# A graph layer over a dense 8192 x 8192 matrix: finer loads for the last twelve row tiles, other early requests in the first rounds

**Trace summary.** One profiled execution on the slowest core, in us unless ns is written; L12 is line 12 of the kernel. 1 busy time (PEld: TensorE's weight loads), 2 busy tenths in 40 slices (PEclk: granted clock), 3 DMA queues, 4 the chain that ended last, 5 costly groups with the idle time before them and its releaser, 6 DMA issues.

```text
span 639.0 us, 7220 instructions
## 1 busy us (share of the span) xinstructions
PE 555.6 (87%) x2112; PEld 380.4 (60%) x2112; DVE 606.8 (95%) x810; ACT 141.1 (22%) x409; POOL 14.5 (2%) x14
## 2 busy tenths in 40 slices
PE   0689999999988899888998888889888899999996
PEld 0566666666655566565666656566555666666664
DVE  7989999999999899898998989899898999999998
ACT  3442212221221122121221221221211221222121
POOL 0070000000000000000000000000000000000000
PEclk9799999999999999999998999989999999999999
DMA  9999999999999999999999999999999999999998
GB/s 371 443 409 406 438 443 429 437 431 416 449 434 419 443 420 433 447 437 425 434 438 425 438 437 426 437 418 441 437 429 431 420 441 439 415 426 428 432 425 324
DMA packets 11845, 272.68 MB, mean 427 GB/s; under 512 B 1472, under 2 KB 1600, under 8 KB 3776
## 3 DMA queue, kind: packets, MB, share of 16 engines
q1 hardware_dynamic: 11120, 271.78, 99.1%
q10 hardware_dynamic: 720, 0.85, 0.4%
HBM read 270.53 MB, written 2.10 MB: 427 GB/s over the span
## 4 chain that ended last, share of the span: by engine, by line
PE 39%; DMA 36%; DVE 17%; issue 6%; DVEq 1%; ACT 0%; SPq 0%
PE gram L335 38%; DMA adj_rows<-adj 36%; DVE adj_rows L282 14%; PE gram L347 1%; DVE total L228 1%; DVEq L282 1%; DVE h L229 1%; DVE squares L234 1%; DMA base<-x 1%; DVE h L251 0%; ACT hT L411 0%; DVE hilo L261 0%; DVEq L291 0%; DVE hilo L260 0%; SPq L140 0%
## 5 line engine op out<-in xcount | busy, mean ns | idle before, releaser
L282 DVE SCALAR_TENSOR_TENSOR adj_rows<-adj_rows,gram 128x1536 f32<-128x1536 f32 (+1 forms) x384 | 577.2, 1573 | 24.5 <-PE gram L335 14.4
L335 PE MATMUL gram<-hT,weights 128*128 128x512 f32 x2048 | 544.7, 410 | 56.1 <-DVE adj_rows L282 53.1
L335 PEld LDWEIGHTS gram<-hT,weights 128*128 128x128 f32 x2048 | 370.6, 190 | 229.0 <-DVE adj_rows L282 157.5
L415 ACT CAST weights<-hT 128x128 fp32r (+1 forms) x64 | 27.5, 430 | 344.6 <-PE gram L335 330.7
L447 ACT ACTIVATE unread<-partial 128x6 f32 (+1 forms) x63 | 13.1, 208 | 113.2 <-DVE adj_rows L282 113.1
L282 DVE DVE_READ_ACCUMULATOR adj_rows<-adj_rows,gram (+1 forms) x384 | 32.1, 83 | 0.0
L347 PE MATMUL gram<-ident,hilo 128*128 128x128 f32 x64 | 11.8, 350 | 22.0 <-DVE hilo L261 21.4
L417 ACT CAST weights<-hT 64x128 fp32r (+1 forms) x64 | 28.4, 444 | 0.7
L416 ACT CAST weights<-hT 64x128 fp32r (+1 forms) x64 | 28.4, 444 | 0.7
L347 PEld LDWEIGHTS gram<-ident,hilo 128*128 128x128 f32 x64 | 9.8, 182 | 24.0 <-issue 19.0
L451 ACT ACTIVATE base<-base,outer (+1 forms) x63 | 22.0, 349 | 7.2
(11 more groups left out here) (19 smaller groups left out, 6.2 us busy)
## 6 DMA issues: line engine op xcount, KB each, us to landing
adj_rows<-adj SPq DMA_DIRECT2D x22, 6144.0 KB, 24.8
adj_rows<-adj SPq DMA_DIRECT2D x21, 4096.0 KB, 25.1
adj_rows<-adj SPq DMA_DIRECT2D x18, 2048.0 KB, 25.4
out<-base SPq DMA_DIRECT2D x1, 1792.0 KB, 31.1
adj_rows<-adj SPq DMA_DIRECT2D x1, 1536.0 KB, 26.2
adj_rows<-adj SPq DMA_DIRECT2D x1, 1280.0 KB, 28.9
base<-x SPq DMA_DIRECT2D x3, 256.0 KB, 3.9
base<-x ACTq DMA_DIRECT2D x3, 256.0 KB, 4.2
```

The source lines that it names most:

```text
L282: return nc.vector.scalar_tensor_tensor(out=a, in0=a, scalar=-R_CONST, in1=products, op0=ALU.mult, op1=ALU.mult, accum_out=accum)
L335: ins = nc.tensor.matmul(out_j, weights[:, k % 2, s, :], hT[:, c + j:c + j + BANK], start=(s == 0), stop=(s == 1))
L415: nc.scalar.copy(weights[:, r % 2, 0, :], rows[:, b, r, :])
```

**Old kernel.**

| | before |
|---|---|
| time, median of 3 runs (lowest to highest) | 640.08 us (639.33 to 640.75) |
| the profiled execution's own time, and its span | 640.86 us, 639.0 us |
| VectorE busy | 606.8 us (95%) |
| TensorE matmul busy | 555.6 us (87%) |
| DMA queue that carries `adj` | 271.78 MB, 99.1% of 16 engines' span |
| all DMA | 272.68 MB, mean 427 GB/s |
| granted TensorE clock, mean | 0.984 |

**Reference program.**

```python
def _L0_gnn_ref(t, x, A):
    Ax = A @ x
    outer = R_CONST * jnp.sum(x * Ax, axis=1, keepdims=True)   # R_CONST = 0.01
    return F_CONST - B_CONST * x - outer                       # 1.0, 0.1
h = jnp.maximum(_layernorm(x, axis=-1), 0.0)                   # x: 8192 x 64, float32
x = x + _L0_gnn_ref(L0_gnn_t, h, adj)                          # adj: 8192 x 8192, float32
return x
```

**Modification.** Round 12 is asked in whole row tiles instead of units, and rounds 13, 14 and 15, twelve row tiles, in halves (the last row tile in four pieces as before). In rounds 1 and 2 the first unit has its first two halves asked together when two halves are free, and the third when it is free. The second unit of round 1 keeps its single early half; the second unit of round 2 is asked as one request of three halves. Semaphore counts follow.

```diff
--- before.py
+++ after.py
@@ -29,8 +29,10 @@
 
     UNITS = [(0, 3), (3, 3), (6, 2)]
 
-    LATE = [(i, n) for i in (1, 2) for n in (0, 1)]
-    MR = NI - 3
+    LATE = {(1, 0): 2, (1, 1): 1, (2, 0): 2}
+    WR = 1
+    TR = 3
+    MR = NI - TR - WR
     BANK = 512
     BANKS = 8
 
@@ -57,7 +59,7 @@
 
     PIECES = [piece_columns(u)[1] for u in range(NP)]
     HALVES = [sum(PIECES[:3]), sum(PIECES[3:])]
-    TAIL = [HALVES] * (2 * SLOTS - 1) + [[sum(PIECES[:2]), sum(PIECES[2:4]), PIECES[4], PIECES[5]]]
+    TAIL = [HALVES] * (TR * SLOTS - 1) + [[sum(PIECES[:2]), sum(PIECES[2:4]), PIECES[4], PIECES[5]]]
     TAIL_LOADS = [[(sum(widths[:i]), w) for i, w in enumerate(widths)] for widths in TAIL]
     NW = NT - len(TAIL)
 
@@ -103,7 +105,7 @@
         unit_loaded = [sem(f"unit_loaded{n}") for n in range(len(UNITS))]
         row_loaded = [sem(f"row_loaded{k}") for k in range(SLOTS)]
 
-        piece_loaded = [[sem(f"piece_loaded{k}_{j}") for j in range(max(len(TAIL[k]), len(TAIL[k + SLOTS])))]
+        piece_loaded = [[sem(f"piece_loaded{k}_{j}") for j in range(max(len(widths) for widths in TAIL[k::SLOTS]))]
                         for k in range(SLOTS)]
 
         early_loaded = {(i, n): sem(f"early_loaded{i}_{n}") for i, n in LATE}
@@ -144,19 +146,19 @@
 
                 sp.wait_ge(gram_used, (b * RB + i - 1) * RP + halves * (NP // 2))
 
-            def load_late(b, i, n):
+            def load_late(b, i, n, early):
                 begin, halves = UNITS[n]
-                halves_used(b, i, begin + 1)
-                c = begin * HC
-                sp.dma_start(adj_rows[:, c:c + HC],
-                             adj_v[b, :, i * SLOTS * N + c:i * SLOTS * N + c + HC]).then_inc(early_loaded[b * RB + i, n], 16)
+                halves_used(b, i, begin + early)
+                c, end = begin * HC, (begin + early) * HC
+                sp.dma_start(adj_rows[:, c:end],
+                             adj_v[b, :, i * SLOTS * N + c:i * SLOTS * N + end]).then_inc(early_loaded[b * RB + i, n], 16)
                 halves_used(b, i, begin + halves)
-                load(b, i, n, 1)
-
-            def load_round(b, i):
-                for n, (begin, halves) in enumerate(UNITS):
-                    halves_used(b, i, begin + halves)
-                    load(b, i, n)
+                load(b, i, n, early)
+
+            def load_unit(b, i, n):
+                begin, halves = UNITS[n]
+                halves_used(b, i, begin + halves)
+                load(b, i, n)
 
 
             for q in range(NQ):
@@ -164,27 +166,29 @@
                 sp.dma_start(base[:, q * QB:end, :], x_v[:, q * QB:end, :]).then_inc(x_loaded[q], 16)
             for n in range(len(UNITS)):
                 load(0, 0, n)
-            for b, i in ((0, 1), (1, 0)):
-                load_late(b, i, 0)
-                load_late(b, i, 1)
-                halves_used(b, i, 2 * SLOTS)
-                load(b, i, 2)
-            load_round(1, 1)
-            with sp.Fori(2, NB - 2) as b:
+            for g in range(1, 4):
+                for n in range(len(UNITS)):
+                    if (g, n) in LATE:
+                        load_late(g // RB, g % RB, n, LATE[g, n])
+                    else:
+                        load_unit(g // RB, g % RB, n)
+            with sp.Fori(2, MR // RB) as b:
                 for i in range(RB):
-                    load_round(b, i)
-            load_round(NB - 2, 0)
-
-            for k in range(SLOTS):
-                halves_used(NB - 2, 1, 2 * k + 2)
-                sp.dma_start(adj_rows[:, k * N:(k + 1) * N],
-                             adj_v[NB - 2, :, (SLOTS + k) * N:(SLOTS + k + 1) * N]).then_inc(row_loaded[k], 16)
-            for r in range(R):
-                k = r % SLOTS
-                halves_used(NB - 1, r // SLOTS, 2 * k + 2)
-                for j, (c, w) in enumerate(TAIL_LOADS[r]):
+                    for n in range(len(UNITS)):
+                        load_unit(b, i, n)
+
+            for g in range(MR, MR + WR):
+                b, i = g // RB, g % RB
+                for k in range(SLOTS):
+                    halves_used(b, i, 2 * k + 2)
+                    c = (i * SLOTS + k) * N
+                    sp.dma_start(adj_rows[:, k * N:(k + 1) * N], adj_v[b, :, c:c + N]).then_inc(row_loaded[k], 16)
+            for t in range(len(TAIL)):
+                b, r, k = (NW + t) // R, (NW + t) % R, t % SLOTS
+                halves_used(b, r // SLOTS, 2 * k + 2)
+                for j, (c, w) in enumerate(TAIL_LOADS[t]):
                     sp.dma_start(adj_rows[:, k * N + c:k * N + c + w],
-                                 adj_v[NB - 1, :, r * N + c:r * N + c + w]).then_inc(piece_loaded[k][j], 16)
+                                 adj_v[b, :, r * N + c:r * N + c + w]).then_inc(piece_loaded[k][j], 16)
 
 
             sp.wait_ge(out_ready, NT - R)
@@ -297,18 +301,19 @@
                 for k in range(SLOTS):
                     sum_row_tile(i, k)
 
-            for k in range(SLOTS):
-                dve.wait_ge(row_loaded[k], 16)
-                for u in range(NP):
-                    dve.wait_ge(gram_ready, MR * RP + (k * NP + u + 1))
-                    c, w = piece_columns(u)
-                    sum_columns(k, c, w, partial[:, MR * SLOTS + k, u:u + 1]).then_inc(gram_used, 1)
+            for i in range(WR):
+                for k in range(SLOTS):
+                    dve.wait_ge(row_loaded[k], i * 16 + 16)
+                    for u in range(NP):
+                        dve.wait_ge(gram_ready, i * RP + (MR * RP + k * NP + u + 1))
+                        c, w = piece_columns(u)
+                        sum_columns(k, c, w, partial[:, i * SLOTS + (MR * SLOTS + k), u:u + 1]).then_inc(gram_used, 1)
 
             def piece_landed(k, c):
 
                 for j, (first, _) in enumerate(TAIL_LOADS[k]):
                     if first == c:
-                        uses = 1 if k < SLOTS or j >= len(TAIL[k - SLOTS]) else 2
+                        uses = sum(j < len(widths) for widths in TAIL[k % SLOTS:k + 1:SLOTS])
                         dve.wait_ge(piece_loaded[k % SLOTS][j], 16 * uses)
 
             for k in range(len(TAIL)):
@@ -458,7 +463,7 @@
                 act.wait_ge(gram_ready, b * (R * NP) + (r - 1) * NP)
                 lay_weights(b, r)
 
-            def early_half(i, k):
+            def early_part(i, k):
 
                 for n, (begin, _) in enumerate(UNITS):
                     if (i, n) in LATE and begin // 2 == k:
@@ -468,14 +473,14 @@
                 if r == 1:
                     act.wait_ge(base_ready, 1)
                 else:
-                    early_half(1, r - SLOTS)
+                    early_part(1, r - SLOTS)
                     next_weights(0, r)
                 if r >= 2:
                     finish(0, r - 2)
             act.wait_ge(base_ready, NQ)
             with act.Fori(1, NB) as b:
                 for r in range(R):
-                    early_half(2, r)
+                    early_part(2, r)
                     next_weights(b, r)
                     if r < 2:
                         finish(b - 1, r + R - 2)
```

**Forecast.** The prediction took the reading of adj to bound the kernel. Its terms, 0.5 + 0.1 + 0.3 - 0.2, were summed to about 0.6 us more, and it forecast 640.6 us, range 639.1 to 642.0.

**After the run.** New time over old: 1.0021, so close to no change.

The changed kernel takes 640.96 us (median of 21 runs), the kernel before 639.77 us beside it (median of 21, one of them 2,773 us, the others from 639.30 to 640.75); the ratio is 1.0021, 95% interval 1.0015 to 1.0027. It is slower by 1.2 to 1.3 us, or 0.21%.

A forecast was written before the change was run, and what follows sets the result against it.

The forecast's parts named there:

- the kernel is bound by the reading of `adj`: Whole kernel: DMA share is 1.00 in middle and tail, VectorE has idle time in the middle, 37.33 us busy of 40.
- The gain from catching up earlier, 0.2 us: Tail: with twelve row tiles in halves VectorE catches up some tiles earlier and waits for landings; gain 0.2 us, at most 0.9.
- Plus 0.5 us: Tail: four row tiles more in halves, 16.8 MB at 427 instead of 433 GB/s, cost 39.3 instead of 38.8 us.
- The head, plus 0.4 us: Rounds 1 and 2: a moved gap after about 45.4 us, 0.1 us longer, and a late request near 100 us, 0.3 us.

**Why the prediction was right within its range, and which of its terms were not.**

The forecast was 640.6 us, 0.5 us more than the 640.08 us known then. The 21 runs of each kernel gave 640.96 against 639.77 us, a ratio of 1.0021 (1.0015 to 1.0027): about 1.2 us more, twice the difference that was forecast. The time itself came closer, within 0.4 us, partly because the three runs known then lay 0.3 us above the later median. The prediction held a change within 0.2% the likeliest (0.58) and gave 0.25 to one slower by more; the 0.21% measured lie at that border. Its terms, 0.5 + 0.1 + 0.3 - 0.2, make 0.7 us; it wrote about 0.6, and the forecast took 0.5.

In what follows a half is half a row tile (2.1 MB), a round four row tiles, and a unit a request of two or three halves. The tail is the change in rounds 12 to 15, the head the change in rounds 1 and 2.

**The main cause is the tail.** The new tail alone, with the early requests of before, took 640.79 us against 639.75 (1.0015, 1.0006 to 1.0024). The new early requests alone took 639.74 us against 639.75. The kernel is bound by its DMA stream, and the tail puts two things into it, each tried alone on the kernel before:

- *More requests.* In mid-stream a request of three halves takes 14.53 us, one of two 9.71 and one of a single half 4.895. The steps are 4.82 us per half, so each request costs 0.075 us at each of the three sizes. Thirteen requests more, with the same bytes, the same tail and VectorE's code as long as before, cost 1.06 us (640.67 against 639.61; 1.0019, 1.0010 to 1.0028), or 0.08 us each. The new tail has five more: about 0.4 us.
- *More code.* With every request as it was and one round of VectorE's code written out behind its loop, the kernel took 640.45 us against 639.61 (1.0013, 1.0004 to 1.0022): 0.84 us. Instructions come over the same DMA engines, in packets of 8 KB that take 0.31 to 0.33 us, and the data packet right behind on the same engine took 1.27 us in place of 0.61 in this trace. Such packets came at 521.9 and 606.5 us in place of one at 558.7. Across the second, the landing of a half slipped by 0.97 us (5.87 us in place of 4.90), and it did not come back: the spread between the first and the last engine stayed as wide. The trace of the changed kernel has them at 519.3, 601.1 and 603.2 us, and the half under way at 601 to 604 us took 5.23 us.

0.4 and 0.84 us make 1.2 us. That is the tail's 1.04 us within the intervals. How the medians of the change divide between the two stays open, but the single traces show both parts. From the end of round 11 to the landing of the last row tile but one, the first of the 16 engines took 146.5 us in all four traces with the new tail, against 146.1 to 146.2 us in the others: 0.35 us more, about what five requests should cost. The last engine fell behind the first by a further 0.27 us in the changed kernel's own trace and by 0.2 to 0.7 us in the other three with the new tail, in steps at the packets of code; with the old tail it was 0.0 to 0.2 us, 0.5 us with the thirteen requests more, and 1.3 us with the longer code alone. So the packets cost more in some executions than in others, according to which engine they fall on. SyncE's code, which is longer too in the change, was not tried alone. The tail's two parts make up 0.4 to 1.0 us in these traces. The rest of the 1.2 us was not located: the ends of round 11 lie 1.5 us apart among single traces, the kernel before's own being the latest.

Term by term:

- *That the kernel is bound by the reading of `adj`* held. VectorE was to catch up earlier and to wait for landings, and so it did: from 588 us on it waits 0.3 us for almost every half.
- *The gain from catching up earlier, 0.2 us,* was not there. VectorE had already caught up before the half of 623.2 us in the kernel before, and in the changed kernel that half landed no earlier (VectorE started on it at 623.35 us).
- *Plus 0.5 us, since a stretch asked in halves moves 427 GB/s and one in units 433,* had the right sign and nearly the right size for the requests (0.4 us). The reason was not given then: there are more requests for the same bytes. A round has eight requests in halves and three in units; five times 0.075 us on 38.8 us lowers 433 to 429 GB/s, most of the difference.
- *The head, plus 0.4 us,* was wrong: later requests in rounds 1 and 2 were to leave the DMA engines idle twice, for 0.1 and 0.3 us more. It costs nothing that can be measured (639.74 against 639.75 us; and 639.51 us with only the early half of round 2 taken away). Engines did stand idle, for up to 0.96 us near 46 us and near 100 us in the changed kernel's trace. What failed was the step from an idle engine to a later end. A request has landed when the last of 16 engines is done, and it can be another engine: with the new early requests alone two engines idled for 0.83 and 1.02 us, and the landing was 0.23 us late. And late landings of this kind were there before: the kernel before has one near 64 us (0.2 to 1.8 us late in five traces with the old requests of round 1), which the new requests mostly remove, and they bring one near 117 us (0.2 to 1.1 us late in three traces). That the two cancel is read from these single traces; the medians show only that nothing is left.
- *The code* was not in the sum at all. Alone on the kernel before it cost 0.84 us, twice the requests; whether it is the larger part in the changed kernel too is not shown.

So the mechanism was half of it: the requests were in the sum, by their rate, and the code was not. That the sum came near is luck: a head cost of 0.4 us that did not exist stood in for about half of the code's.

The Trainium skill, "Runtime: NRT & Kernel Launch", section "Instruction fetch mechanics", says that the sequencer fetches its next block of code over a DMA queue of its own while the present one runs, and that crossing a block's boundary is mostly hidden. For VectorE that agrees: in the kernel with only longer code its timeline has no wait at 606.5 us that a landing doesn't explain. For the DMA engines it is not hidden here: 0.97 us on one landing in that trace. The blocks that it names are of 16 KiB; the packets in these traces are of 8 KB, but for one of 16 KB near 42 us.

**What to carry to other kernels.**

In a kernel whose DMA engines are busy from end to end, everything that they carry counts, requests (0.075 us each here) and code as well as data: one round of a loop written out cost 0.84 us here, and the finer waits that it allowed brought nothing. Finer loads at the end pay only until the consumer has caught up with the landings; look first whether it already waits for one before the end. An idle DMA engine is a cost only if it finishes last: judge a gap by when the last of the counts comes, in the kernel before as well as after.

**What the runs showed of the hardware that was not expected.**

- A request has a price in mid-stream, with the queue full: 0.075 us on each engine. The Trainium skill, "DMA: Bandwidth & Descriptors", section "Anatomy of one DMA", which describes requests from GpSimd, calls the write of the count essentially free; for SyncE's requests here that agrees, since the 4-byte packet of the count took 0.009 us in the kernel before. The price lies in the data packets: those of 16, 32 and 48 KB took 0.615, 1.217 and 1.819 us there, steps of 0.602 us, which leaves 0.013 us on top of each packet's bytes, and a request has eight of them on an engine (0.10 us; the records of neighbours overlap by 3 to 4 ns).
- A packet of code costs its engine two to three times its own duration. In the nine traces there are 19 such packets of 8 KB between 500 and 630 us, and right behind each one a data packet took 0.4 to 0.7 us longer than others of its size (18 of 16 KB took 1.02 to 1.27 us in place of 0.61, one of 32 KB 1.88 us in place of 1.22); no other packet of these two sizes between 110 and 632 us did. Why the packet behind is longer was not found out.
- Whether that is seen depends on the engine. The landing was 0.97 us later in one trace, 0.49 us in another (558.3 us, the kernel with 13 requests more: 5.39 in place of 4.90 us), and 0.01 us in a third (558.7 us, the kernel before), where the engine was not the last.
- A lag of one engine was hardly made up in these traces, where every request gives every engine the same nine packets. In the changed kernel the spread between first and last count stayed between 2.31 and 2.40 us from 117 to 599 us; it changed in steps, in the head and at packets of code. After 120 us no step back was larger than 0.12 us in any of the nine traces.
